# Graph attention on eight cores: two loads of adj under way, later residual rows, and the last head's extra plane for all destination tiles

**Profile.** How to read it: one execution, slowest core, us unless ns; L and a number is a source line. 1 busy time by engine, 2 the same in 40 slices (tenths; PEclk the granted TensorE clock), 3 DMA queues, 4 the chain that set the end, 5 groups by cost and what they waited for, 6 DMA issues and landing times.

```text
span 246.9 us, 11669 instructions; the slowest of 8 cores (243.9 to 246.9 us)
## 1 busy us (share of the span) xinstructions
PE 215.5 (87%) x5335; PEld 207.8 (84%) x5335; DVE 222.6 (90%) x364; ACT 202.6 (82%) x225; POOL 52.4 (21%) x93
## 2 busy tenths in 40 slices
PE   0799987778999999999999999999999999939900
PEld 0647987777999999999999999999999999929900
DVE  0679999999999999989999999999999999973880
ACT  2067998779999599999999999999999999980030
POOL 1009600200211122212222132222130000003451
PEclk9999999979999999999999999999999999976995
DMA  4996999997576757766676676766661000000011
GB/s 70 287 340 43 69 81 79 92 112 80 47 50 45 52 45 50 60 47 45 48 51 47 48 57 51 48 46 46 54 50 11 7 3 5 3 0 3 3 49 36
DMA packets 13264, 14.56 MB, mean 59 GB/s; under 512 B 1568, under 2 KB 12192, under 8 KB 13216
## 3 DMA queue, kind: packets, MB, share of 16 engines
q0 software_dynamic: 9216, 8.39, 48.1%
q1 hardware_dynamic: 3712, 5.44, 8.2%
q10 hardware_dynamic: 288, 0.00, 0.1%
HBM read 38.47 MB, written 0.52 MB: 158 GB/s over the span
## 4 chain that ended last, share of the span: by engine, by line
ACT 61%; DVE 17%; issue 10%; PE 6%; DMA 3%; POOL 0%; SPq 0%; POOLq 0%; ACTq 0%; DVEq 0%
ACT masks L434 56%; ACT feat L441 5%; DVE masks L517 3%; DMA feat<-in_xT 3%; DVE masks L550 3%; PE ps L349 2%; DVE val L557 2%; DVE x_max L605 2%; PE ps L382 2%; PE ps L361 1%; DVE feat L564 1%; PE ps L392 1%; DVE masks L541 1%; DVE stats L710 1%; DVE hs L694 1%
## 5 line engine op out<-in xcount | busy, mean ns | idle before, releaser
L382 PE MATMUL ps<-feat,masks 128*128 128x66 f16 x3328 | 184.3, 195 | 10.2 <-DVE masks L550 5.0
L434 ACT ACTIVATE masks<-d_rows,s_all 128x1024 fp8e4<-128x1024 f32 x161 | 169.3, 1135 | 0.1
L382 PEld LDWEIGHTS ps<-feat,masks 128*128 128x128 fp8e4 x3328 | 150.7, 99 | 12.1 <-DVE masks L550 6.5
L392 PE MATMUL ps<-feat,adj 128*128 128x99 f16 (+1 forms) x1024 | 135.2, 214 | 0.5 <-issue 0.5
L389 PE MATMUL ps<-feat,masks 128*128 128x66 f16 x768 | 87.2, 194 | 0.0
L550 DVE TENSOR_TENSOR masks<-masks,adj 128x1024 uint32<-128x1024 uint32 x64 | 77.9, 1217 | 3.5 <-ACT masks L434 3.3
L286 POOL DMA_DIRECT2D adj<-in_adj x64 | 41.9, 660 | 139.0 <-PE ps L392 122.6
L517 DVE TENSOR_SCALAR masks<-d_rows,s_all 128x1024 fp8e4<-128x1024 f32 x95 | 68.4, 744 | 0.8 <-ACT d_rows L455 0.8
L392 PEld LDWEIGHTS ps<-feat,adj 128*128 128x128 fp8e4 x1024 | 66.1, 97 | 0.7 <-issue 0.7
L389 PEld LDWEIGHTS ps<-feat,masks 128*128 128x128 fp8e4 x768 | 50.5, 98 | 0.0
L541 DVE SCALAR_TENSOR_TENSOR masks<-masks,adj 128x192 uint32<-128x192 uint32 x64 | 22.3, 348 | 0.1
(11 more groups left out here) (69 smaller groups left out, 50.3 us busy)
## 6 DMA issues: line engine op xcount, KB each, us to landing
adj<-in_adj POOLq DMA_DIRECT2D x64, 128.0 KB, 4.6
feat<-in_xT SPq DMA_DIRECT2D x8, 512.0 KB, 10.7
xb<-in_x_own SPq DMA_DIRECT2D x1, 512.0 KB, 13.8
out_rows<-hs SPq DMA_DIRECT2D x4, 128.0 KB, 1.8
w_nat<-in_w_nat SPq DMA_DIRECT2D x1, 64.0 KB, 2.6
w_ext<-in_w_t SPq DMA_DIRECT2D x1, 64.0 KB, 3.7
bias_rows<-in_bias SPq DMA_DIRECT2D x1, 64.0 KB, 15.0
att<-in_att_src ACTq DMA_DIRECT2D x1, 0.5 KB, 3.1
```

The source lines that it names most:

```text
L382: pe.matmul(ps[:, t, h * HALF:(h + 1) * HALF], masks[:, slot, h, nodes], feat[:, jt, h, level * HALF:(level + 1) * HALF], start=jt == 0 an ...
L392: mm = pe.matmul(ps[:, t, own * HALF:own * (HALF + V)], adj8[:, jt % ADJ_RING, nodes], by_level[:, jt, level, 1, 0:own, :], start=False, s ...
L434: op = act.activation(masks[:, i % RING, h, :], d_rows[:, h, :], ACT.Relu, bias=s_all[:, i, h:h + 1], saturate=False)
```

**Timings so far.**

| what | value |
|---|---|
| time, median of 3 runs (lowest to highest) | 249.75 us (248.78 to 249.98) |
| time of the profiled execution | 248.64 us |
| its span, slowest core (all eight) | 246.9 us (243.9 to 246.9) |
| busy: PE, DVE, ACT, POOL | 215.5, 222.6, 202.6, 52.4 us |
| from 60 to 210 us, of 150: PE, DVE, ACT busy | 149.0, 148.8, 147.5 us |
| granted TensorE clock, 60 to 210 us; 210 to 231; 231 to 247 | 1.00; 0.84; 0.77 |
| loads of adj: count, median from issue to landing, GpSimd's time for one issue | 64, 4.6 us, 0.66 us |
| load of the residual's rows, issue to landing | 13.8 us |

**Reference program.**

```python
def _L0_gnn_ref(x, adj_matrix, weight, att_src, att_dst, bias):
    h_prime = (x @ weight.T).reshape(n, heads, f_out)          # n = 8192, heads = 4, f_out = 32
    alpha_src = jnp.sum(h_prime * att_src, axis=-1)
    alpha_dst = jnp.sum(h_prime * att_dst, axis=-1)
    C = alpha_src[None, :, :] + alpha_dst[:, None, :]
    adj_t = adj_matrix.T[..., None]
    tau = adj_t * jnp.exp(jnp.maximum(0.2 * C, C))
    tau_sum = jnp.sum(tau, axis=1, keepdims=True)
    att_weights = tau / tau_sum
    z = jnp.einsum('mnh,nhf->mhf', adj_t * att_weights, h_prime)
    return z.reshape(n, heads * f_out) + bias
x = _layernorm(x + _L0_gnn_ref(x, adj, weight, att_src, att_dst, bias), axis=-1)
```

**Patch.** A load of adj is issued only once the load two before it has landed. The residual's rows and the bias are loaded once 52 source tiles' masks are done, in place of 4. The last head's extra plane covers all 256 words of a source tile's row in place of 192, and TensorE uses it in all eight destination tiles; the separate closing arithmetic of the first two tiles goes, and all parts use the form with seven counted steps.

```diff
+IN_FLIGHT = 2
+OWN_AFTER = 52
-FIRST_OWN_PART = 1
-SHARED_TILES = 2
...
-            sp.wait_ge(masks_ready, 4)
+            sp.wait_ge(masks_ready, OWN_AFTER)
             sp.dma_start(xb[:, :, :], x_own.rearrange("(t p) k -> p t k", p=P)).then_inc(own_in, 16)
...
             for i in range(NT):
+                if i >= IN_FLIGHT:
+                    gp.wait_ge(adj_in[(i - IN_FLIGHT) % ADJ_RING], 16 * ((i - IN_FLIGHT) // ADJ_RING + 1))
                 if i >= ADJ_RING:
                     gp.wait_ge(tile_used, i - ADJ_RING + 1)
                 gp.dma_start(adj8[:, i % ADJ_RING, :], adj[i * P:(i + 1) * P, :]).then_inc(adj_in[i % ADJ_RING], 16)
...
-                gp.wait_ge(epi, closing_steps(k + 1))
+                gp.wait_ge(epi, (k + 1) * 7)
...
                 slot, nodes = jt % RING, slice(t * P, (t + 1) * P)
-                own = OWN if t >= SHARED_TILES else HEADS
-                for h in range(own):
+                for h in range(OWN):
...
-                for h in range(own, HEADS):
+                for h in range(OWN, HEADS):
...
                 for level in range(2):
-                    mm = pe.matmul(ps[:, t, own * HALF:own * (HALF + V)], adj8[:, jt % ADJ_RING, nodes],
-                                   by_level[:, jt, level, 1, 0:own, :],
+                    mm = pe.matmul(ps[:, t, ALONE:SHARED], adj8[:, jt % ADJ_RING, nodes], by_level[:, jt, level, 1, 0:OWN, :],
...
             def other_edges(i):
-                slot, words = i % RING, slice(SHARED_TILES * P // 4, ND // 4)
+                slot = i % RING
...
-                dve.scalar_tensor_tensor(out=mask_words[:, slot, HEADS:HEADS + OWN_HEADS, words],
-                                         in0=mask_words[:, slot, OWN:HEADS, words], scalar=EDGE_WORD,
+                dve.scalar_tensor_tensor(out=mask_words[:, slot, HEADS:HEADS + OWN_HEADS, :],
+                                         in0=mask_words[:, slot, OWN:HEADS, :], scalar=EDGE_WORD,
...
-                if k < FIRST_OWN_PART:
-                    attention_4(k)
-                else:
-                    attention(k)
+                attention(k)
```

More of the change, by code:

```diff
@@ L70, in gat_resnorm @@
     SUMS = SHARED + OWN_HEADS * 2 * HALF
-    TOGETHER = HEADS * HALF
     BANK = 512
@@ L145, in gat_resnorm @@
         all_edges = ps[:, :, ALONE:SHARED]
-        by_head_4 = ps[:, 0:SHARED_TILES, 0:TOGETHER].rearrange("p t (h q v) -> p t h q v", h=HEADS, q=2)
-        all_edges_4 = ps[:, 0:SHARED_TILES, TOGETHER:TOGETHER + HEADS * V]
         own_sums = d_rows[:, :, :].rearrange("p h n -> p (h n)")[:, 0:DT * 2 * OWN_HEADS * V].rearrange(
@@ L224, in rows_needed @@
             return (ROW_HEADS.index(h) + 1) * NH
-        def closing_steps(k):
-            return sum(6 if m < FIRST_OWN_PART else 7 for m in range(k))
         def part(k):
@@ L540, in other_edges @@
                 dve.wait_ge(adj_in[i % ADJ_RING], 16 * (i // ADJ_RING + 1))
-                dve.scalar_tensor_tensor(out=mask_words[:, slot, HEADS:HEADS + OWN_HEADS, words],
-                                         in0=mask_words[:, slot, OWN:HEADS, words], scalar=EDGE_WORD,
-                                         in1=adj_words[:, i % ADJ_RING, :, words].to_broadcast([P, OWN_HEADS, words.stop - words.start]), op0=ALU.bitwise_xor,
+                dve.scalar_tensor_tensor(out=mask_words[:, slot, HEADS:HEADS + OWN_HEADS, :],
+                                         in0=mask_words[:, slot, OWN:HEADS, :], scalar=EDGE_WORD,
+                                         in1=adj_words[:, i % ADJ_RING, :, :].to_broadcast([P, OWN_HEADS, ND // 4]), op0=ALU.bitwise_xor,
                                          op1=ALU.bitwise_and).then_inc(others_ready, 1)
@@ L644, in _ @@
                 step(what)
+            EPI = 7
             def attention(k):
@@ L649, in attention @@
                 dve.wait_ge(sums_done, tiles.stop)
-                before = closing_steps(k)
+                if k == 0:
+                    dve.wait_ge(q_ready, 1)
                 dve.tensor_reduce(own_sums[:, tiles, :, :, :].rearrange("p t o q v -> p t (o q) v"), own_head[:, tiles, :, :, :], AX.X, ALU.add).then_inc(epi, 1)
@@ L654, in attention @@
                                   .to_broadcast([P, PART, OWN, V]), ALU.mult)
-                dve.wait_ge(epi, before + 1)
+                dve.wait_ge(epi, k * EPI + 1)
                 dve.tensor_tensor(main[:, tiles, OWN:HEADS, :], own_sums[:, tiles, :, 0, :],
@@ L658, in attention @@
                                   .to_broadcast([P, PART, OWN_HEADS, V]), ALU.mult).then_inc(epi, 1)
-                dve.wait_ge(epi, before + 2)
+                dve.wait_ge(epi, k * EPI + 2)
                 dve.tensor_tensor(main_rows[:, tiles, 0:OWN * V], main_rows[:, tiles, 0:OWN * V], all_edges[:, tiles, :], ALU.add)
@@ L662, in attention @@
                                   ALU.add).then_inc(epi, 1)
-                dve.wait_ge(epi, before + 3)
+                dve.wait_ge(epi, k * EPI + 3)
                 dve.tensor_tensor(main[:, tiles, 0:OWN, :], main[:, tiles, 0:OWN, :], by_head[:, tiles, :, 1, :],
                                   ALU.subtract).then_inc(epi, 1)
[L666 to L687, removed]
+                dve.wait_ge(epi, k * EPI + 4)
                 dve.reciprocal(inv_den[:, tiles, :], main[:, tiles, :, FO]).then_inc(epi, 1)
-                dve.wait_ge(epi, done + 1)
+                dve.wait_ge(epi, k * EPI + 5)
                 dve.tensor_tensor(inv_den[:, tiles, :], inv_den[:, tiles, :],
-                                  head_size[:, :].rearrange("p (a h) -> p a h", a=1).to_broadcast([P, n, HEADS]),
+                                  head_size[:, :].rearrange("p (a h) -> p a h", a=1).to_broadcast([P, PART, HEADS]),
                                   ALU.mult).then_inc(epi, 1)
-                dve.wait_ge(epi, done + 2)
+                dve.wait_ge(epi, k * EPI + 6)
                 dve.tensor_tensor(y[:, tiles, :].rearrange("p t (h f) -> p t h f", h=HEADS),
@@ L696, in divide @@
                                   inv_den[:, tiles, :].rearrange("p t (h o) -> p t h o", o=1)
-                                  .to_broadcast([P, n, HEADS, FO]), ALU.mult).then_inc(epi, 1)
+                                  .to_broadcast([P, PART, HEADS, FO]), ALU.mult).then_inc(epi, 1)
             def residual_last():
                 tiles = part(NPART - 1)
-                dve.wait_ge(epi, closing_steps(NPART))
+                dve.wait_ge(epi, NPART * EPI)
                 dve.wait_ge(xb_ready, 1)
```

**Forecast.** The mask producers, ScalarE and VectorE, were taken to bound the kernel, VectorE with 3.3 us of slack. The terms +1.0 - 0.3 + 0.1 = +0.8 us gave 250.5 us, range 248.8 to 252.7.

**Effect.** Change in run time: +0.56%.

| what | value |
|---|---|
| before, median of 20 runs | 249.38 us |
| changed, median of 20 runs (lowest to highest) | 250.78 us (249.59 to 251.95) |
| ratio changed to before, 95% interval | 1.0056 [1.0041, 1.0072] |
| profiled execution: time; span of the slowest core (all eight) | 250.55 us; 248.5 us (245.6 to 248.5) |

The change costs 1.4 us (250.78 - 249.38), by the interval 1.0 to 1.8 us. In some executions two or more cores run at a granted clock of 0.81 until past 150 us; where this makes the whole clearly slower the execution is left out of the ratios, so a ratio is not the quotient of the medians quoted, and lines shown are of cores at full clock.

The account below looks back on a forecast made before the run.

Parts of the forecast that it names:

- The plane costs 67 ns more a tile: VectorE's extra plane, per source tile: 64 more words at 1.04 ns a word were to add 67 ns.
- 4.3 us of added work, 3.3 us absorbed by VectorE's waits for ScalarE, 1.0 us left: VectorE's mask making over 64 source tiles: slack was to absorb 3.3 of 4.3 us added, leaving +1.0 us.
- nothing holds ScalarE up from 60 us on: Mask making from 60 us on: ScalarE and VectorE were taken to run unhindered, 2.9 us a source tile.
- TensorE has less to do and gains nothing from it: TensorE's products during mask making: 3.5 us less work in all, but it only reaches its wait for masks sooner.
- The products behind the last mask save 0.3 us: TensorE's products after the last mask: five groups at 0.66 us, each a twelfth shorter, counted as -0.3 us.
- The first part's closing arithmetic, 0.7 us longer, fits before the next part, give or take 0.1 us: Closing arithmetic at the end: about 0.7 us longer, done before the next part at 229.0 us; counted as +0.1 us.
- Spreading the loads of adj and moving the residual's rows change nothing: Loads of adj and residual's rows: at most 0.3 us gained in the start, counted as nothing.
- the prediction's 2.65 us: Loads of adj, two under way: one per 2.65 us with 0.66 us of issue, below the 2.9 us a source tile.

**Why the prediction's number held and its account of the added work did not.**

**The outcome and its main cause.** The forecast was 250.5 us, 0.8 us more than the 249.75 us then known. The kernel became 1.4 us slower, 250.78 against 249.38 us (ratio 1.0056, interval 1.0041 to 1.0072). The main cause is the extra plane's added 70 ns in each of the first 17 source tiles. Until then VectorE has no wait for ScalarE and sets the pace, and it hands ScalarE the last relative terms (the terms that ScalarE's last exponentials need) late: ScalarE waits 2.5 us for them before and 3.1 us after. From then on ScalarE is busy without a pause, 133.0 us of the 133.0 from 88 to 221 us, and sets the pace itself. The measure is the distance from the first to the last keep, VectorE's instruction that completes a source tile's masks. With the plane widened in the first 17 source tiles only, it grew from 193.2 to 194.2 us, the same as with the whole change; with it widened in the other 47 only, it stayed at 193.2 us.

**"The plane costs 67 ns more a tile."** Right: 418 against 348 ns, 70 ns. This was the slope between the 192-word and the 1,024-word instruction. The Trainium skill, "VectorE: DVE Perf Modes", in its section on the TRN2 errata, gives an fp32 tensor_tensor add of N elements as (N + 151) / 0.96 ns. The trace agrees within 1%, though the keep is bitwise: this tensor_tensor on 1,024 words took 1,216 ns against 1,224 by the formula. The extra plane, another kind of instruction with a scalar besides, took 418 ns against 424 at 256 words and 348 against 357 at 192.

**"4.3 us of added work, 3.3 us absorbed by VectorE's waits for ScalarE, 1.0 us left."** The 1.0 us was measured, but this step is the one that failed: it subtracted two totals that don't lie in the same stretch. It rested on the reading that nothing holds ScalarE up from 60 us on, and missed ScalarE's wait of 2.5 us at 84 to 86 us (147.5 us busy of 150). Those waits come behind 80 us (0.7 us between 80 and 110, 2.5 us behind 200), when ScalarE sets the pace. The work ahead of source tile 17, 17 x 70 ns = 1.2 us, can't be absorbed by them. It made ScalarE wait 1.0 us longer: 0.7 us more for the relative terms (3.2 to 3.9) and 0.2 to 0.4 us more for the products. The work behind source tile 17, 47 x 70 ns = 3.3 us, was absorbed wholly. That 1.0 us came out of both sums is luck. The prediction's account would have put the early planes at no cost; alone they cost the full 1.0 us. Moving the relative terms three source tiles ahead shows the path directly: the distance fell to 191.2 us in the kernel before, and only to 193.5 us in the changed one, whose VectorE has just 0.7 us of waits to give.

**"TensorE has less to do and gains nothing from it."** Right for the masks. Its waits for masks averaged 1.3 us over the eight cores before (0 to 5.0) and 6.6 us after (1.0 to 12.7), and the masks come no sooner. But the masks were not the limit on every core: before, TensorE's matmuls had no listed wait for masks on four of the eight cores, and on one of these, core 2, 27.1 us passed from the start of the last keep to the end, the longest of all. Its span, 246.8 us, was 0.1 us short of the slowest.

**"The products behind the last mask save 0.3 us."** This term had the wrong sign on the slowest core. Each group of ten matmuls did get shorter at half clock, 0.61 against 0.66 us, but eight groups ran so in place of five, and from the start of the last keep to VectorE's second part of closing arithmetic it took 8.05 us in place of 7.55. In the kernel before the clock fell just after 219 us, after TensorE had worked only 0.09 us from 218 to 219, and was full again at 226.0 us, amid unbroken work. In the changed kernel it fell just before 222 us, again while TensorE waited for masks, and was full again at 228.6 us. The Trainium skill, "TensorE: Matmul & The Clock Gate", in "What's actually happening", says that the clock is gated down by default and released by activity; the trace agrees in direction. Only some cores met this: two of eight before and three of eight after started the products behind the last mask at half clock, the others at full. Over all cores the time from the start of the last keep to the end averaged 24.9 us both before and after, with single cores from 23.9 to 27.1 us, which is too wide to show or rule out 0.3 us.

**"The first part's closing arithmetic, 0.7 us longer, fits before the next part, give or take 0.1 us."** It fits, and the 0.1 us was not there. On the slowest cores it took 2.66 us against 2.26, 0.4 us longer, and VectorE then still waited 0.8 us for TensorE's products (0.5 us before). What comes behind took 17.9 us in both.

**"Spreading the loads of adj and moving the residual's rows change nothing."** Right for the masks: with these two edits alone the distance from first to last keep stayed at 193.2 us, and VectorE waited for adj on no core. A load took 4.8 to 4.9 us, so two under way give one per 2.8 us with the issue, still below 2.9 (the prediction's 2.65 us should read 2.63 from its own numbers). But the loads alone made the kernel 0.5% faster (interval 0.9912 to 0.9993), which the prediction put at nothing. That some or all of it comes from TensorE, which did 287 matmuls in place of 222 between 40 and 50 us on one core and so had no arrears to make up by the last masks, is argued from the trace and not shown by a run. In the changed kernel whether the loads still gave something is open: with them it stood at 1.0056 and without them, the plane alone, at 1.0036, and the intervals overlap. One possible reason, not shown, is that the plane's fewer products had already left TensorE waiting for masks (5.4 us on average with the plane alone, against 1.3 before).

**What stays open.** Of the 1.4 us, 1.0 us is shown in the masks. The other 0.4 us is no more than the intervals' width; between the two profiled executions' slowest cores, 0.5 us lie in the last products at half clock, but which cores meet the half clock differs, so this is not shown to be the change's. In the two profiles the first keep comes 0.4 us later on the average of the eight cores (27.35 against 27.75 us), but the loads alone had it at 27.24 and the plane alone at 27.18 us, so this is scatter of the start rather than the change.

**What to carry to other kernels.**

Slack absorbs only work that lies in its own stretch: before subtracting an engine's idle total from added work, ask for each stretch who waits for whom, and look for handovers where the pace passes from one engine to another. Here VectorE was the slower engine up to one handover, ScalarE behind it, and the wait of the *other* engine at that handover (2.5 us, in the list of waits all along) was both where the change's cost went in and where 2 us of mask making were to be had by moving two short instructions. A distance between two events inside the paced stretch (first to last keep, the same to 0.2 us on eight cores) tells causes apart where medians of the whole time need dozens of runs.

**What the runs showed of the hardware.**

With the kernel before's loads, the DMA engines' share from 40 to 50 us was 1.02 to 1.06 and TensorE made 170 to 222 matmuls there at a granted clock of 0.98 to 1.00. With two loads of adj under way and the residual's rows later, the four cores at full clock had 287 to 289, at a share of 0.70 to 0.74. The narrower products don't bring this: in the changed kernel, with the same loads, it was 279 to 295 (share 0.66 to 0.77), and with the plane alone, loads as before, 177 to 228 (share 1.04 to 1.07). TensorE's lost time stands in the trace as idle with no releaser (on core 2 before, 5.4 us in two pieces ahead of L382 between 36 and 60 us), not as a wait for masks. What held it while the DMA engines were full is not settled by these runs.
